# Where the next unit's residual products stand in TensorE's order: between the turned norm and the gate products, or behind the up products

## The chip, the cores and the metric

The kernel runs on the 8 cores of one Trainium2 chip. Each core computes two of the sixteen sequences with the same program, and the cores don't exchange data. The time is the device time of the slowest core in microseconds. Below, PE is TensorE, PEld its weight loads, ACT ScalarE, DVE VectorE, POOL GpSimd.

## The reference, cut to what matters

The model is two attention-and-feed-forward stages ahead (layer norms, a gated cross attention with a state-space convolution, a mixture of experts, a second cross attention), and then six layers of local attention with a feed-forward part. The change lies in the six layers, which are this loop over `DEPTH` = 6 for each sequence of 128 tokens by 128 features:

```python
def shift_tokens(t):
    a, s = jnp.split(t, 2, -1)
    s = jnp.pad(s, ((0, 0), (1, 0), (0, 0)))[:, :-1]
    return jnp.concatenate([a, s], -1)

def ffn_layer(x, g, bln, W1, b1, W2, b2):
    mu = x.mean(-1, keepdims=True)
    var = ((x - mu) ** 2).mean(-1, keepdims=True)
    xn = (x - mu) / jnp.sqrt(var + 1e-05) * g + bln
    hg = xn @ W1 + b1
    a, gate = jnp.split(hg, 2, -1)
    return a * jax.nn.gelu(gate, approximate=False) @ W2 + b2

for i in range(DEPTH):
    x = attn_layer(shift_tokens(x), Wqkv[i], q_scale[i], k_scale[i], Wo[i]) + x
    x = ffn_layer(shift_tokens(x), ln_g[i], ln_b[i], W1[i], b1[i], W2[i], b2[i]) + x
```

`attn_layer` has 16 heads of 64, normalises queries and keys, turns them by position, and lets each token see its own window of 32 and the one before.

## The kernel before

A unit is one layer of one of the core's two sequences: `UNITS` = 12, unit n belongs to sequence n mod 2 and layer n // 2. Units of the two sequences alternate, so that the attention of one unit overlaps the feed-forward part of the other. Unit n+2 is the next layer of unit n's sequence; it needs unit n's output.

Every engine has its own order of work, written out by hand: calls of small functions, one after the other, in each engine's block. There is no planner. Semaphores, kept in the dictionary `done`, carry a count for each kind of step; a wait for `done["xab"]` at n + 1 means that the step has been done for units 0 to n. Each engine works its list strictly in order, so a waiting instruction holds everything behind it.

The steps that matter here, with PE's order in the loop at L1204:

- `attended` (DVE, L1674) adds the attention's projection to the residual and gives `xa` (trace name x_attended). `shifted` (PE, L1077, L1078) brings the shifted form into PSUM, `moments_out` (DVE) takes mean and variance, `root_of_variance` (POOL, L655) the inverse root, `normed` (DVE, L1624) makes `xn`, `normed_turned` (PE, L1093) transposes it and `normed_out` (ACT, L1252) brings it to SBUF as `xnT`.
- `attended_kept` (POOL, L650) makes `xab`, which is `xa` plus the bias of the layer's last product (trace name x_attended_b). In POOL's order it stands straight ahead of the root for units 2 and later (L729), straight behind the root for unit 1 (L719), and for unit 0 behind the root, one addition of the turned keys and one pair of table products (`turned(1, 1, 1)` and `layer_tables(1, 1)`, L705 to L707).
- `gate_up` (PE, L947) and `linear_up` (PE, L953) are the two halves of the feed-forward part's first product. Between them stands `scores` (PE, L963 and L970) of the other sequence's unit. ACT does the gelu of the gate half (L1263), DVE multiplies the two (`gated`, L1632) in three parts and counts each one in `done["gate"]`.
- `maxima` (DVE, L1640), `exps` (ACT, L1284) and so on are the softmax of the other unit.
- `next_residual` (PE, L1084, L1085) writes `xab`, turned and shifted, into the PSUM tile `xT`, and `down_turned` (L985, L986) adds the down products of unit n on top of it. The sum is the turned and shifted input of unit n+2; ACT copies it to `xsT` (`x_out_turned`, L1272). In the trace the products show as passes of half the columns each: `next_residual` has four matmuls in a unit, `down_turned` twelve. The last two units have no next layer, and `next_residual` then only waits.
- `down` (PE, L995) is the same product in untransposed form.

`xT` is the first 128 columns of the PSUM bank that also takes the second half of the values, `v1`. `values_out` (ACT, L1246) empties that bank and counts in `done["vo1"]`.

Of the kernel before, what the change touches and what calls it, by code (L numbers as in the profile page):

```python
# [73 lines left out]
UNITS = B * DEPTH  # L74
# [102 lines left out]
def flamingo(nc, a, out):  # L177

    with ExitStack() as ctx:
# [3 lines left out]
        def sem(name):  # L183
            return ctx.enter_context(nc.semaphore(name))
# [158 lines left out]
        def blocks(p):  # L343
# [28 lines left out]
        done = {name: sem(name) for name in (  # L372
            "xsT", "kA", "kB", "qA", "qB", "ksqA", "ksqB", "qsqA", "qsqB", "kmA", "kmB", "qmA", "qmB", "kaddA", "kaddB", "qaddA", "qaddB", "ss",
# [116 lines left out]
        def weight(n, at, width):  # L490
            w = unit(n)[2]
            return WL[:, w, at:at + width]
# [249 lines left out]
        def _(pe):  # L742
# [192 lines left out]
            def array_kept_busy_last(step):  # L935

                pe.wait_ge(done["vo0"], UNITS)
                for _ in range(LAST_BUSY[step]):
                    pe.matmul(pC[:, 0, 0:128], zeros[:], zeros[:], start=True, stop=True)

            def gate_up(n):

                if n == UNITS - 1:
                    array_kept_busy_last("gate")
                pe.wait_ge(done["xnTo"], n + 1)
                for c in range(FC):
                    ins = pe.matmul(bank["hg"][:, 128 * c:128 * c + 128], weight(n, W_1 + FP + 128 * c, 128), xnT[:], start=True, stop=True)  # L947
                ins.then_inc(done["hg"], 1)

            def linear_up(n):  # L950

                for c in range(FC):
                    ins = pe.matmul(bank["ha"][:, 128 * c:128 * c + 128], weight(n, W_1 + 128 * c, 128), xnT[:], start=True, stop=True)  # L953
                ins.then_inc(done["ha"], 1)
# [25 lines left out]
            def down_turned(n):  # L980

                if n + B < UNITS:
                    for c in range(FC):
                        pe.wait_ge(done["gate"], FC * n + c + 1)
                        pe.matmul(bank["xT"][0:64], weight(n, W_2 + D * c, 64), mT[:, c, 1:T + 1], start=False, stop=(c == FC - 1), skip_group_check=True)  # L985
                        ins = pe.matmul(bank["xT"][64:128], weight(n, W_2 + D * c + 64, 64), mT[:, c, 0:T], start=False, stop=(c == FC - 1), skip_group_check=True)  # L986
                    ins.then_inc(done["zT"], 1)
# [24 lines left out]
            def values(n, j):  # L1012

                pe.wait_ge(done["newt" if j else "qmA" if n else "kmA"], n + 1)
                pe.matmul(bank[f"v{j}"], xsT[:], weight(n, W_QKV + 2 * INNER + 512 * j, 512), start=True, stop=True).then_inc(done[f"v{j}"], 1)  # L1015
# [12 lines left out]
            def norms_spread(n):  # L1028

                if n == 0:  # L1030
                    pe.wait_ge(done["vo1"], 1)
                for name, heads in (("qr", query_heads), ("kr", key_heads)):
                    for c in range(4):
                        if n:
                            at = slice(32 * c, 32 * c + 32)
                            ins = pe.matmul(spread(n, name)[:, c, :], heads[at, c, :], rnT[at, :], start=True, stop=True, tile_position=(32 * c, 0), skip_group_check=True)  # L1036
                        else:
                            ins = pe.matmul(spread(n, name)[:, c, :], heads[:, c, :], rnT[:], start=True, stop=True)
                    ins.then_inc(done[name], 1)

            def probs_turned(n, g):

                if n == UNITS - 1:
                    array_kept_busy_last(f"probs {LAST_GROUPS.index(g)}")
                pe.wait_ge(done[f"pm{g}"], n + 1)
                for i in range(4):
                    ins = pe.transpose(group(g)[:, 128 * i:128 * i + 128], prob[:, 4 * g + i, :], ident[:])  # L1047
                ins.then_inc(done[f"PT{g}"], 1)

            def outputs(n, j):  # L1050

                if n == UNITS - 1:
                    array_kept_busy_last(f"outputs {j}")
                if n == UNITS - 1:
                    pe.wait_ge(done[f"p{2 * j}"], n + 1)
                pe.wait_ge(done[f"p{2 * j + 1}"], n + 1)
                pe.wait_ge(done["km" + "BA"[j]], min(n + 2, UNITS))
                for h in range(8 * j, 8 * j + 8):
                    o, at = E * (h % 2), T * (h % 8 // 2)
                    ins = pe.matmul(bank[f"O{j}"][o:o + E, at:at + T], v[:, n % 2, E * h:E * h + E], probT[:, h, :], start=True, stop=True)  # L1060
                ins.then_inc(done[f"O{j}"], 1)

            def projected(n, j):

                if n == UNITS - 1:
                    array_kept_busy_last(f"projected {j}")
                pe.wait_ge(done[f"oT{j}"], n + 1)
                for c in range(4 * j, 4 * j + 4):
                    ins = pe.matmul(bank["y"], oT[:, c, :], weight(n, W_O + D * c, D), start=(c == 0), stop=(c == 7))  # L1069
                ins.then_inc(done[f"y{j}"], 1)  # L1070

            def shifted(n):

                if n == UNITS - 1:
                    array_kept_busy_last("shifted")
                pe.wait_ge(done["x1"], n + 1)
                pe.matmul(bank["sh"][:, 0:64], shift[:], xa[:, 64:128], start=True, stop=True)  # L1077
                pe.matmul(bank["sh"][:, 64:128], ident[:], xa[:, 0:64], start=True, stop=True).then_inc(done["sh"], 1)  # L1078

            def next_residual(n):  # L1080

                pe.wait_ge(done["xab"], n + 1)
                if n + B < UNITS:
                    pe.matmul(bank["xT"][0:64], xab[:, 0:64], ident[:], start=True, stop=False, skip_group_check=True)  # L1084
                    ins = pe.matmul(bank["xT"][64:128], xab[:, 64:128], shift[:], start=True, stop=False, skip_group_check=True)  # L1085
                    ins.then_inc(done["zx"], 1)

            def normed_turned(n):

                if n == UNITS - 1:  # L1090
                    array_kept_busy_last("normed")
                pe.wait_ge(done["xn"], n + 1)
                pe.transpose(bank["xnT"], xn[:], ident[:]).then_inc(done["xnT"], 1)  # L1093
# [110 lines left out]
            for h in range(3, UNITS + 3):  # L1204
                mid, old, late = h - 1, h - 2, h - 3
                if late < UNITS:
                    probs_turned(late, 3)
                    outputs(late, 0)
                    outputs(late, 1)
                    projected(late, 0)  # L1210
                    projected(late, 1)
                    shifted(late)
                if old < UNITS:
                    norms_spread(old)
                    values(old, 1)
                    values(old, 0)
                if late < UNITS:
                    normed_turned(late)
                    gate_up(late)
                if old < UNITS:  # L1220
                    scores(old)
                if late < UNITS:
                    linear_up(late)
                    next_residual(late)
                    down_turned(late)
                    down(late)
                if mid < UNITS:
                    rows_of(mid, 0, 1)
                    rows_of(mid, 0, 0)
                if old < UNITS:  # L1230
                    probs_turned(old, 2)
                if mid < UNITS:
                    rows_of(mid, 1, 1)
                    rows_of(mid, 1, 0)
                if old < UNITS:
                    probs_turned(old, 1)
                    probs_turned(old, 0)
                if mid < UNITS:
                    squares_summed(mid)
# [1084 lines left out]
```

## Time and profile before

| | |
|---|---|
| median of 3 runs | 437.78 us (437.4 to 437.84) |
| profiled execution, its own time | 436.5 us |
| its span, slowest core (core 5) | 434.5 us; the cores lie between 432.6 and 434.5 us |
| busy share of the span: PE, DVE, ACT, POOL | 81%, 64%, 61%, 41% |
| chain that ended last, by engine | PE 42%, ACT 20%, DVE 7%, issue 2% |

The span goes from a core's first to its last instruction; the time holds what lies around it too. A busy share is a mean over stages that are bound by different things. The chain that ended last follows the work back from the last instruction, at each step to what released it. Times of rows are microseconds from the span's start, and "idle before" in square brackets is the engine's idle time ahead of the row with what ended it.

### The profile page before, as it was taken

What the parts mean: (1) busy time and instruction counts of PE and PEld (TensorE: products, weight loads), DVE (VectorE), ACT (ScalarE), POOL (GpSimd) and SP (SyncE); (2) the same over time, 40 slices, a digit from 0 to 9 for tenths busy, and PEclk for the clock granted to TensorE, in tenths of its full rate; (3) what the DMA queues carried; (4) which work ended last, traced back from release to release, by engine and by line L of the source; (5) the groups of instructions that cost most, each with busy time, mean ns of one, the idle gap of its engine ahead of it and who ended that gap; (6) DMA issues with size and microseconds to landing.
All of it is one profiled execution on the core that took longest, in us unless ns stands there. A gap on an engine that the chain in (4) does not pass through costs nothing.

```text
span 434.5 us, 10177 instructions; the slowest of 8 cores (432.6 to 434.5 us)
## 1 busy us (share of the span) xinstructions
PE 353.2 (81%) x4046; PEld 286.4 (66%) x4046; DVE 279.4 (64%) x739; ACT 263.1 (61%) x819; POOL 176.9 (41%) x187
## 2 busy tenths in 40 slices
PE   0041887789888696999999999999999999999897
PEld 0020756479777475868686868686868686868686
DVE  0877759464464765667676757575757575757562
ACT  5932211237774413859595959595959595959572
POOL 0019201334125070675473737373735353544400
PEclk9999999589999977999999999999999999999999
DMA  4999000000000700000070007000700070000000
GB/s 104 293 317 351 24 0 1 2 0 2 1 2 8 242 2 2 2 2 2 2 249 2 2 2 249 2 2 2 248 3 2 2 243 10 2 2 2 2 7 8
DMA packets 4323, 25.99 MB, mean 60 GB/s; under 512 B 971, under 2 KB 2100, under 8 KB 3252
## 3 DMA queue, kind: packets, MB, share of 16 engines
q1 hardware_dynamic: 4276, 25.34, 17.9%
q8 instruction: 32, 0.52, 0.5%
q14 instruction: 15, 0.12, 0.1%
HBM read 25.21 MB, written 0.13 MB: 58 GB/s over the span
## 4 chain that ended last, share of the span: by engine, by line
PE 42%; ACT 20%; DVE 7%; issue 2%; POOLq 0%; POOL 0%; ACTq 0%
ACT arena L1284 13%; PE pAB L970 6%; PE pD L1060 6%; PE pD L1069 6%; PE pC L1015 6%; PE pC L1024 4%; ACT arena L1278 3%; PE pD L947 3%; DVE nm L1640 2%; PE pAB L1047 2%; PE pAB L1036 2%; PE pC L1009 1%; ACT xnT L1252 1%; PE pAB L885 1%; PE pD L1077 1%
## 5 line engine op out<-in xcount | busy, mean ns | idle before, releaser
L645 POOL TENSOR_TENSOR arena<-arena,rsum 128x512 f32<-128x512 f32 x44 | 45.7, 1040 | 94.3 <-DVE rsum L1654 94.3
L1284 ACT ACTIVATE arena<-pAB,nm 128x128 f32<-128x128 f32 x192 | 68.4, 393 | 9.8 <-DVE nm L1640 9.8
L639 POOL TENSOR_TENSOR arena<-arena 128x512 f32<-128x512 f32 x48 | 59.9, 1268 | 19.2 <-DVE arena L1580 19.2
L1640 DVE TENSOR_REDUCE nm<-pAB 128x4 f32<-128x512 f32 x48 | 31.5, 680 | 33.3 <-PE pAB L970 33.3
L1284 ACT ACTIVATION_READ_ACCUMULATOR arena<-pAB,nm 128x1 f32 x192 | 44.8, 233 | 0.0
L1246 ACT COPY arena<-pC 128x512 f32<-128x512 f32 x24 | 13.9, 578 | 36.3 <-PE pC L1015 36.3
L1580 DVE TENSOR_TENSOR arena<-pC,tables 128x1024 f32<-128x1024 f32 x26 | 30.6, 1219 | 5.7 <-ACT arena L1278 5.7
L747 PE MATMUL pAB<-ident_sb,XD 128*128 128x128 f32 x2 | 0.9, 445 | 36.3 <-DVE XD L174 36.3
L1580 DVE TENSOR_TENSOR arena<-pD,tables 128x1024 f32<-128x1024 f32 x22 | 25.9, 1221 | 4.6 <-ACT arena L1278 4.6
L1009 PE MATMUL pC<-xsT,WL 128*128 128x128 f32 x208 | 27.0, 286 | 1.5 <-ACT xsT L1272 1.5
L1047 PE MATMUL pAB<-ident_sb,arena 128*128 128x128 f32 x192 | 27.6, 276 | 0.2
L1292 ACT COPY arena<-pAB 128x512 f32<-128x512 f32 x46 | 26.0, 677 | 2.7 <-PE pAB L1047 1.7
L1009 PEld LDWEIGHTS pC<-xsT,WL 128*128 128x128 f32 x208 | 25.8, 201 | 2.3 <-ACT xsT L1272 1.2
L970 PE MATMUL pAB<-arena 32*128 32x128 f32 x768 | 26.1, 285 | 0.0
L970 PEld LDWEIGHTS pAB<-arena 32*128 32x128 f32 x768 | 23.8, 195 | 2.9 <-issue 2.9
L1060 PE MATMUL pD<-arena 128*64 128x128 f32 x384 | 25.4, 278 | 0.0
L1015 PE MATMUL pC<-WL,xsT 128*128 128x512 f32 x48 | 24.9, 639 | 0.0
L747 PEld LDWEIGHTS pAB<-ident_sb,XD 128*128 128x128 f32 x2 | 0.4, 180 | 37.1 <-issue 37.1
L1429 ACT ACTIVATE arena<-pD,CO 128x128 f32<-128x128 f32 x64 | 18.1, 367 | 10.8 <-PE pD L877 8.1
L1069 PE MATMUL pD<-WL,arena 128*128 128x128 f32 x192 | 24.6, 281 | 0.0
L1060 PEld LDWEIGHTS pD<-arena 128*64 128x64 f32 x384 | 20.8, 136 | 4.4 <-ACT arena L1292 2.6
L1069 PEld LDWEIGHTS pD<-WL,arena 128*128 128x128 f32 x192 | 22.3, 191 | 2.1 <-issue 2.1
(332 smaller groups left out, 880.1 us busy)
## 6 DMA issues: line engine op xcount, KB each, us to landing
WL<-w_l SPq DMA_DIRECT2D x6, 2624.0 KB, 11.5
arena<-mw SPq DMA_DIRECT2D x1, 2048.0 KB, 16.3
WL<-mw SPq DMA_DIRECT2D x1, 2048.0 KB, 22.0
W<-w SPq DMA_DIRECT2D x1, 972.0 KB
R<-r SPq DMA_DIRECT2D x1, 840.0 KB, 9.4
W<-w SPq DMA_DIRECT2D x1, 568.0 KB, 10.7
rope_sb<-rope SPq DMA_DIRECT2D x1, 384.0 KB
B<-l_b SPq DMA_DIRECT2D x1, 384.0 KB
```

The source lines that it names most:

```text
L639: pool.tensor_tensor(r[:, 4 * x + 1 + half, :], r[:, 4 * x + 1 + half, :], r[:, 4 * x + 3 * (1 - half), :], ALU.add).then_inc(done[f"{name ...
L645: pool.tensor_tensor(prob[:, in_group(g), :], prob[:, in_group(g), :], rsum[:, in_group(g)].unsqueeze(2).to_broadcast([T, 4, T]), ALU.mult ...
L970: ins = pe.matmul(group(g)[:, 128 * c:128 * c + 128], r[at, 1 + half, c, :], r[at, 5 + half, c, :], start=False, stop=(c == 3 and half == ...
L1009: ins = pe.matmul(rows(n, name)[:, 128 * c:128 * c + 128], weight(n, W_QKV + x * INNER + 512 * half + 128 * c, 128), xsT[:], start=True, s ...
L1015: pe.matmul(bank[f"v{j}"], xsT[:], weight(n, W_QKV + 2 * INNER + 512 * j, 512), start=True, stop=True).then_inc(done[f"v{j}"], 1)
L1047: ins = pe.transpose(group(g)[:, 128 * i:128 * i + 128], prob[:, 4 * g + i, :], ident[:])
L1060: ins = pe.matmul(bank[f"O{j}"][o:o + E, at:at + T], v[:, n % 2, E * h:E * h + E], probT[:, h, :], start=True, stop=True)
L1069: ins = pe.matmul(bank["y"], oT[:, c, :], weight(n, W_O + D * c, D), start=(c == 0), stop=(c == 7))
L1284: ins = act.activation(prob[:, h, :], group(g)[:, 128 * (h % 4):128 * (h % 4) + 128], ACT.Exp, bias=nm[:, h:h + 1], accum_out=psums[:, h:h ...
L1292: act.copy(probT[:, in_group(g), :], chunks(group(g))).then_inc(done[f"p{g}"], 1)
L1580: dve.tensor_tensor(out_, src, tab, ALU.mult).then_inc(done[f"{name}m{b}"], 1)
L1640: dve.tensor_reduce(nm[:, in_group(g)], chunks(group(g)), AX.X, ALU.max, negate=True).then_inc(done[f"neg{g}"], 1)
```

## The change

In `next_residual` a second wait is added, for the copy that empties the bank in which `xT` lies; in the loop the call moves from behind `linear_up` to between `normed_turned` and `gate_up`. The instructions stay the same. Nothing changes on the other engines.

```diff
@@ -1080,6 +1080,7 @@
             def next_residual(n):
 
                 pe.wait_ge(done["xab"], n + 1)
+                pe.wait_ge(done["vo1"], min(n + 2, UNITS))
                 if n + B < UNITS:
                     pe.matmul(bank["xT"][0:64], xab[:, 0:64], ident[:], start=True, stop=False, skip_group_check=True)
                     ins = pe.matmul(bank["xT"][64:128], xab[:, 64:128], shift[:], start=True, stop=False, skip_group_check=True)
@@ -1216,12 +1217,12 @@
                     values(old, 0)
                 if late < UNITS:
                     normed_turned(late)
+                    next_residual(late)
                     gate_up(late)
                 if old < UNITS:
                     scores(old)
                 if late < UNITS:
                     linear_up(late)
-                    next_residual(late)
                     down_turned(late)
                     down(late)
                 if mid < UNITS:
```

## Rows read from the trace of the kernel before

**Rows 1.** Spans of the cores: us from first to last instruction, mean granted clock.
```profile
core 4: 434.2 us, clock 0.972
core 5: 434.5 us, clock 0.969
```
**Rows 2.** Chain of waits, core 5, one unit of the loop: start, us, what.
```profile
250.42 0.30 DVE x_attended L1674
...
254.18 0.47 ACT xnT L1252
254.69 0.94 PE pD L947 x6
...
260.29 0.27 ACT xsT L1272
...
272.35 0.30 DVE x_attended L1674
```
**Rows 3.** Timeline of the same unit, core 5: start, us, engine, line, operation.
```profile
253.83 0.31 PE L1093 MATMUL pD<-ident_sb,xn 128*128 128x128 f32 x1
254.69 0.94 PE L947 MATMUL pD<-xnT,WL 128*128 128x128 f32 x6 [0.55 <-ACT xnT L1252]
...
258.78 0.32 PE L1084 MATMUL pC<-ident_sb,x_attended_b 128*64 128x128 f32 x1
...
258.94 0.27 PE L1084 MATMUL pC<-ident_sb,x_attended_b 128*64 128x128 f32 x1
...
259.29 0.13 PEld L985 LDWEIGHTS pC<-mT,WL 128*64 128x64 f32 x1 [0.32 <-DVE mT L1632]
```
**Rows 4.** Who waited for DVE's gated products (L1632), core 5: us in total, times.
```profile
  PEld pC L985: 3.2, 10
```
**Rows 5.** Timeline, core 5, POOL and ACT ahead of the gate products, unit of rows 2.
```profile
250.96 0.45 POOL L650 TENSOR_TENSOR x_attended_b<-x_attended,B 128x128 f32<-128x128 f32 x1
253.17 0.58 ACT L1246 COPY arena<-pC 128x512 f32<-128x512 f32 x1 [2.63 <-PE pC L1015]
```
**Rows 6.** Timeline, core 5, unit 0 (first of the loop): PE, POOL.
```profile
188.03 0.31 PE L1093 MATMUL pD<-ident_sb,xn 128*128 128x128 f32 x1
188.21 1.83 POOL L618 TENSOR_SCALAR tables<-rope_sb,LC 128x256 f32<-128x256 f32 x2
188.89 0.94 PE L947 MATMUL pD<-xnT,WL 128*128 128x128 f32 x6 [0.55 <-ACT xnT L1252]
...
190.00 0.46 POOL L650 TENSOR_TENSOR x_attended_b<-x_attended,B 128x128 f32<-128x128 f32 x1
190.12 2.07 PE L970 MATMUL pAB<-arena 32*128 32x128 f32 x64
```
**Rows 7.** Timeline, core 5, unit 1: POOL, PE.
```profile
208.91 0.46 POOL L650 TENSOR_TENSOR x_attended_b<-x_attended,B 128x128 f32<-128x128 f32 x1
209.97 0.31 PE L1093 MATMUL pD<-ident_sb,xn 128*128 128x128 f32 x1
```
**Rows 8.** Timeline, core 5, PE, ahead of the loop and near the end.
```profile
170.47 0.32 PE L977 MATMUL pC<-ident_sb,XD 128*64 128x128 f32 x1 [1.08 <-DVE XD L174]
171.90 3.58 PE L1009 MATMUL pC<-xsT,WL 128*128 128x128 f32 x16 [1.00 <-ACT xsT L1272]
175.28 2.09 PE L1009 MATMUL pD<-xsT,WL 128*128 128x128 f32 x16
413.43 0.91 PE L995 MATMUL pD<-WL,mT 128*128 128x128 f32 x6 [1.05 <-DVE mT L1632]
```
**Rows 9.** Core 5 by stretches: busy us of each engine, then PE's granted clock (PEclk).
```profile
172.00:175.50 3.50, 3.50 (x18) 3.50 (x19) 0.62 (x4) 2.65 (x16) 1.60 (x2) 0.52 0.00 0
412.00:420.00 8.00, 6.82 (x58) 6.29 (x56) 7.72 (x19) 6.40 (x33) 0.00 (x0) 1.00 0.03 9
```
**Rows 10.** Core 6, then core 4, the stretch ahead of the loop, same columns.
```profile
164.00:177.00 13.00, 9.42 (x125) 8.57 (x126) 8.14 (x19) 7.66 (x38) 3.83 (x5) 0.87 0.01 1
...
164.00:177.00 13.00, 10.30 (x115) 9.38 (x116) 6.35 (x16) 6.84 (x35) 3.65 (x4) 0.61 0.01 1
```

## The prediction

> **What bounds the kernel now.** I read the spans of the cores first [rows 1]: core 5 is the latest with 434.5 us, core 4 ends 0.3 us ahead of it, so a cost that falls on some cores alone can still set the time. Next the page's busy shares: PE leads with 81%, but no engine is full, so the order of waits decides and not one engine's rate. So I went to the chain of waits over one unit of the loop [rows 2]. It goes through PE from the attention products to the turned norm, through ACT's `xnT`, through the gate products and the other sequence's scores on PE, then through DVE's maxima, the exponentials on ACT, the copy `xsT`, and back to PE. The sum `x_attended` of two following units stands at 250.42 and 272.35: a unit takes 21.93 us, and there are no slack stretches in the chain. Two places are touched by the change, and the timeline shows both. Between the turned norm and the gate products PE is idle for 0.55 us, because ACT must bring `xnT` first [rows 3]. Behind the up products PE runs the four residual passes and then stands idle for 0.32 us, because DVE's first gated part is not there [rows 3]; that wait comes 10 times, 3.2 us in all, once in each of the ten units that have a next layer [rows 4].
>
> **What goes from behind the up products.** Four passes in ten units. They start at 258.78 and 258.94, two at a time, and the last ends at 259.21 [rows 3], so they take 0.43 us of PE from first start to last end. All of it lies in time in which PE waits anyway: the next weight load waits for DVE until 259.29. Without the passes that wait is 0.3 to 0.4 us longer and ends at the same moment, as DVE's first part waits for the up products, and these don't move against the gate products. Gain: 0. Its bounds: nothing, or at most the whole 0.43 us in each of ten units, 4.3 us, if the wait before L985 were not DVE's.
>
> **What comes in ahead of the gate products, in the steady units.** Both waits have ended by then: POOL's `xab` is finished at 250.96 + 0.45 = 251.41 and ACT's copy of the values at 253.17 + 0.58 = 253.75, and the turned norm starts on PE at 253.83 [rows 3, 5]. The turned norm ends at 254.14, the four residual passes take 0.43 us, so PE is through by 254.57. The gate products start at 254.69. The cover is ACT's `xnT` [rows 2]; it leaves 0.12 us. Cost: 0. If the cover were gone, it would be 0.43 us a unit. ACT, DVE and POOL get nothing new in their lists, and no DMA is issued in the moved step. Unit 1 has a shorter lead: its `xab` is finished at 208.91 + 0.46 = 209.37, and the turned norm is at 209.97 [rows 7]. It is covered by 0.6 us. Units 10 and 11 have only the waits, which are over by then.
>
> **Unit 0, where the new place turns into a wait.** Here POOL has one addition and a pair of table products ahead of `xab`. It is finished at 190.00 + 0.46 = 190.46. The turned norm starts on PE at 188.03, and the gate products start at 188.89 [rows 6]. In the old place, behind the up products, PE came to this wait only 258.78 - 254.69 = 4.09 us behind the first gate product, at 192.98 [rows 3, 6], and it cost nothing. In the new place PE stands from the turned norm's end, 188.34, until about 190.50. POOL can't be earlier: its table row starts at 188.21 straight behind the addition, and none of it waits for PE. Then the four passes: from first to second pair 0.16 us, and another 0.21 us until the next load, a little less than the 0.43 us to the last end. So the gate products start at 190.50 + 0.37 = 190.87 instead of 188.89: **+1.98 us**. Behind them in PE's list are the scores, the up and the down products, and all of them are in the chain or ahead of it. ACT's gelus, DVE's maxima and the exponentials wait for PE there, so nobody can work the delay off: the chain has no stretch in which it waits for something that doesn't come from it [rows 2]. Bounds: 190.50 - 188.89 = 1.61 us, if the passes lay wholly beside the gate loads, and 1.61 + 0.43 + 0.16 = 2.2 us.
>
> **What the idle stretch does to PE's clock.** PE stands for 2.15 us in one piece, and all eight cores do so at the same place of the program. Ahead of the loop this trace has two idle pieces of 1.08 and 1.00 us close together [rows 8], and behind them the 16 matmuls of L1009 took 3.58 us; the next 16 took 2.09. The granted clock was 0.52 from 172.0 to 175.5 [rows 9], so it was at the lower level of 1.2 GHz, where 2.4 is full speed. One idle piece of 1.05 us near the end [rows 8] left the clock at 1.00 [rows 9]. In the stretch from 164 to 177 every core lost clock: the least hit ones show a mean of 0.87, core 4 shows 0.61 [rows 10]. Our 2.15 us are as long as the two pieces together, so I expect a fall on most cores, and the work that comes then is gate products (0.94 us) and scores (2.07 us), both in the chain [rows 6]. Its price is that of L1009, 3.58 - 2.09 = 1.5 us for a core that falls. What counts is the latest core. If core 5 falls, it adds 1.5; if it is spared and core 4 falls, 434.2 + 1.5 - 434.5 = 1.2 [rows 1]. I take **+1.4 us**. Bounds: 0 (no late core falls) and 3.0 (two low stretches in a row, as core 4's 0.61 in rows 10 shows that they happen).
>
> The Trainium skill has this as "TensorE: Matmul & The Clock Gate", section "HAM oscillation — how this bites in real kernels": a PE that waits between bursts is throttled and starts the next burst at half speed. Its example has waits of 3 to 5 us. Read strictly by that example, a wait of 2.15 us might pass unpunished, and the sum would be the wait alone; by the falls in this trace, after pieces of about 1 us, it would not. I go with the trace and keep the other reading as a rival.
>
> **The sum.** The profiled execution took 436.5 us by its own time, 1.3 us below the median of the three runs, 437.78. Against its own time: 436.5 + 1.98 + 1.4 = 439.9. The two terms don't depend on that difference, so on the median: 437.78 + 3.4 = **441.2 us**, 0.8% slower.
>
> **The rivals.**
> - *The wait alone.* Unit 0 waits, but the clock stays up on the late cores. For it: the single piece of 1.05 us passed [rows 8], and whether a core falls seems to hang on where the idle time lies, as cores 6 and 4 differ over the same program [rows 10]. Against it: several late cores must all be spared. Time: 437.78 + 1.98 = 439.8.
> - *The wait and a longer fall.* A late core stays low twice as long: 437.78 + 1.98 + 3.0 = 442.8. Against it: behind the wait PE is busy without a pause for over 3 us.
> - *Faster: the residual passes were in PE's way.* If the passes ahead of L985 hold the down products and with them the copy `xsT`, the ten units each give up to 0.43 us: 437.78 + 1.98 - 4.3 = 435.5 without a fall. It decides from 0.2 us a unit, where ten units outweigh unit 0. For it: the copy comes at 260.29 and is in the chain [rows 2]. Against it: the load of L985 waits 0.32 us for DVE in all ten units [rows 4].
> - *The change doesn't do it: unit 0's wait is hidden.* It needs slack of 2 us behind unit 0's gate products, or an `xab` that comes early. The time would be that of before, 437.8. Nothing in the chain speaks for it.
>
> **How the numbers follow.** Wait and fall 0.62; wait alone 0.25; longer fall 0.04; faster 0.05; hidden 0.04. The predicted time is that of the first, 441.2. The range reaches down to the wait alone with its lower bound (437.78 + 1.61 = 439.4) and up to a fall at full price on the latest core with the longer wait (437.78 + 2.2 + 1.5 = 441.5), to which I add 0.5 us, as the runs of this kernel differ by 0.44 us: 439.4 to 442.0. It holds about 0.87 by the cases, less what I may have missed. Within 0.2% (0.9 us) is about what a measurement of this kernel can't tell from no change. Slower by more: 0.62 + 0.25 + 0.04 = 0.91; within: 0.04; faster: 0.05.
>
> **What would show it.** In the timeline of the changed kernel, unit 0's first L1084 stands at `xab`'s end (about 190.5 on core 5) with some 2.1 us of idle time ahead of it, ended by POOL's L650; in the other units L1084 follows L1093 with no wait, L947 still has a wait for `xnT` of 0.1 to 0.3 us, and L985 waits for DVE about 0.6 us instead of 0.32. A unit still takes 21.93 us. The granted clock, 1.00 from 176 us on in the stretches of before, dips behind 190 us on several cores, and L947 or L970 of unit 0 takes up to twice its time there. I am wrong if the unit's period moves by over 0.1 us, if PE in unit 0 waits under 1 us, or, in the second term, if no late core has the dip.

## The result, and the profile after

The changed kernel takes 441.6 us (median of 4 runs, 440.95 to 443.75) against 437.59 us before (4 runs, 437.31 to 437.84): ratio 1.010, 95% interval 1.0064 to 1.0137. It is slower by 4.0 us by the medians and by 4.4 us by the ratio, which is formed from the single runs and isn't the quotient of the medians. The time lies in the range of 439.4 to 442.0, 0.4 us over the predicted 441.2. Here and below, the ratios leave out the executions in a second, slower state, in which cores of one die run some per cent longer at a lower clock whatever the kernel.

The spans of the cores of the profiled execution, which was the slowest of the four with 443.75 us (us, mean granted clock):

```profile
core 0: 436.2 us, clock 0.933
core 1: 437.2 us, clock 0.925
core 2: 439.2 us, clock 0.926
core 3: 441.8 us, clock 0.957
core 4: 440.1 us, clock 0.965
core 5: 437.3 us, clock 0.973
core 6: 436.7 us, clock 0.973
core 7: 436.2 us, clock 0.973
```

In the profiled execution of before all cores ended within 1.9 us of each other; here they lie 5.6 us apart. That alone proves no second cost, as later executions of the kernel before have cores 2.0 to 6.1 us apart. The rows of unit 0 decide. The chain of waits of core 3, the slowest, through unit 0's place (start, us, what):

```profile
189.24 1.24 POOL arena L639
190.47 1.81 POOL tables L618 x2
192.28 0.43 POOL x_attended_b L650
192.71 0.04 issue
192.75 0.48 PE pC L1085
...
193.45 1.58 PE pD L947 x6
195.03 0.58 PE pAB L963 x10
195.61 3.73 PE pAB L970 x64
199.34 0.96 PE pD L953 x6
```

Before, the chain came to the gate products through ACT's `xnT`, in the unit of rows 2 and in unit 0 too (`xnT` at 188.38, gate products at 188.89 on core 5). In unit 0 it now comes through POOL: one addition, two table products, then `xab` (L650), and only then PE. That is the wait. The last three rows are the second cost: the gate products take 1.58 us in the chain and the scores 3.73, where before they took 0.94 us in the chain [rows 2] and 2.07 us on the timeline [rows 6].

The same place on PE's timeline, core 2 first, then core 3 and core 0 (the added line has moved the others: L1094 is the turned norm, L1085 the residual products; the number in brackets is the idle time before):

```profile
190.46 0.31 PE L1094 MATMUL pD<-ident_sb,xn 128*128 128x128 f32 x1
192.94 0.32 PE L1085 MATMUL pC<-ident_sb,x_attended_b 128*64 128x128 f32 x1 [2.17 <-POOL x_attended_b L650]
...
193.31 0.94 PE L947 MATMUL pD<-xnT,WL 128*128 128x128 f32 x6
...
194.54 2.07 PE L970 MATMUL pAB<-arena 32*128 32x128 f32 x64
...
192.75 0.48 PE L1085 MATMUL pC<-ident_sb,x_attended_b 128*64 128x128 f32 x1 [2.17 <-POOL x_attended_b L650]
...
193.38 1.65 PE L947 MATMUL pD<-xnT,WL 128*128 128x128 f32 x6
...
195.54 3.80 PE L970 MATMUL pAB<-arena 32*128 32x128 f32 x64
...
190.00 3.60 PE L970 MATMUL pAB<-arena 32*128 32x128 f32 x64
```

Every core waits the same 2.17 to 2.18 us. Core 2 runs on at full rate; core 3 has gate products and scores at half the rate, core 0 (last row) the scores. The stretch behind the wait (busy us of PE, PEld, DVE, ACT, POOL, then PE's granted clock), cores 1, 3 and 5 in this order:

```profile
192.50:199.50 7.00, 6.55 (x120) 5.75 (x105) 3.83 (x10) 6.71 (x28) 3.64 (x5) 1.00 0.01 4
...
192.50:199.50 7.00, 6.75 (x91) 5.53 (x92) 0.09 (x1) 2.84 (x6) 3.80 (x5) 0.51 0.01 2
...
192.50:199.50 7.00, 6.55 (x101) 5.96 (x94) 3.84 (x10) 5.64 (x26) 2.12 (x3) 0.92 0.01 4
```

The clock is 1.00 on core 1 and 0.51, the lower level of 1.2 GHz, on core 3. What it costs is best read from the step between two units, the start of DVE's sum `x_attended` in unit 0 and in unit 1. These are the rows of core 2, core 0 and core 3:

```profile
187.05 0.29 DVE L1675 TENSOR_TENSOR x_attended<-pD,XD 128x128 f32<-128x128 f32 x1 [0.43 <-PE pD L1069]
210.99 0.29 DVE L1675 TENSOR_TENSOR x_attended<-pD,XD 128x128 f32<-128x128 f32 x1 [0.43 <-PE pD L1069]
...
182.50 0.29 DVE L1675 TENSOR_TENSOR x_attended<-pD,XD 128x128 f32<-128x128 f32 x1 [0.43 <-PE pD L1069]
208.03 0.29 DVE L1675 TENSOR_TENSOR x_attended<-pD,XD 128x128 f32<-128x128 f32 x1 [0.43 <-PE pD L1069]
...
186.86 0.29 DVE L1675 TENSOR_TENSOR x_attended<-pD,XD 128x128 f32<-128x128 f32 x1 [0.48 <-PE pD L1069]
213.79 0.29 DVE L1675 TENSOR_TENSOR x_attended<-pD,XD 128x128 f32<-128x128 f32 x1 [0.43 <-PE pD L1069]
```

The steps are 23.94, 25.53 and 26.93 us; before, all eight cores had 21.93 to 21.95. So the wait alone costs 2.0 us, a short fall of the clock 1.5 us on top, a long one 3.0. Of the eight cores, two kept the clock (1 and 2), four fell for a short while (0, 5, 6, 7; steps of 25.4 to 25.5), two for a long one (3 and 4; 26.9 and 27.0). In the steady units nothing moved: the steps from unit 1 to unit 10 are 21.93 to 21.96 us as before. The step from unit 10 to unit 11 grew by 0.06 us, from 20.95 to 21.01.

A steady unit on core 3, with the turned norm, the residual products and the gate products, and then who waited for DVE's gated products (us in total, times), to be held against rows 4:

```profile
261.07 0.31 PE L1094 MATMUL pD<-ident_sb,xn 128*128 128x128 f32 x1
261.31 0.32 PE L1085 MATMUL pC<-ident_sb,x_attended_b 128*64 128x128 f32 x1
...
261.92 0.38 PE L947 MATMUL pD<-xnT,WL 128*128 128x128 f32 x1 [0.18 <-ACT xnT L1253]
...
  PEld pC L985: 6.4, 10
```

The residual products follow the turned norm without a wait, 0.18 us of the wait for `xnT` are left, and the weight load of L985 waits for DVE 0.64 us in each of ten units instead of 0.32.

Core 3 was slowest for another reason too. It had reached unit 0 late: 186.86 against 182.50 on core 0, both ahead of the changed place, by falls of the clock in the stages before (granted clock from 164 to 180 us 0.68 against 0.89). In this execution the slowest core is the one in which a late arrival and a long fall came together.

### The profile page after: what moved, and what is told of

It reads as the page before. It is cut to its first block, busy times and chain, and to the rows that moved or that the text cites. A ratio compares the mean times of both kernels' runs of the same rounds, so it can differ in the third digit from the quotient of the medians.

```text
span 441.8 us, 10187 instructions; the slowest of 8 cores (436.2 to 441.8 us)
## 1 busy us (share of the span) xinstructions
PE 355.5 (80%) x4046; PEld 288.5 (65%) x4046; DVE 279.1 (63%) x739; ACT 263.4 (60%) x819; POOL 176.9 (40%) x187
## 4 chain that ended last, share of the span: by engine, by line
PE 38%; ACT 20%; DVE 8%; issue 3%; POOL 2%; POOLq 0%; ACTq 0%
ACT arena L1285 14%; PE pAB L970 6%; PE pD L1060 5%; PE pD L1069 5%; PE pC L1015 5%; ACT arena L1279 3%; PE pC L1024 3%; PE pD L947 3%; DVE nm L1641 2%; PE pAB L1036 1%; PE pAB L1047 1%; ACT xnT L1253 1%; PE pAB L885 1%; PE pAB L963 1%; POOL arena L639 1%
## 5 line engine op out<-in xcount | busy, mean ns | idle before, releaser
L970 PE MATMUL pAB<-arena 32*128 32x128 f32 x768 | 27.6, 297 | 0.0
L970 PEld LDWEIGHTS pAB<-arena 32*128 32x128 f32 x768 | 25.1, 205 | 2.9 <-issue 2.9
```

What stands on the lines that cost most here:

```text
L970: ins = pe.matmul(group(g)[:, 128 * c:128 * c + 128], r[at, 1 + half, c, :], r[at, 5 + half, c, :], start=False, stop=(c == 3 and half == ...
```

## The experiments

In all of them the step from unit 0 to unit 1 is the main reading, since it leaves out what happened on a core before; "before" is the kernel before, run beside it on the same chip. Experiments that name the same time of before share its runs. Steps and rows are of one profiled execution with its eight cores, times of all the runs.

**Unit 0 back in the old place.** The rest of the change stays.

```diff
                     normed_turned(late)
-                    next_residual(late)
+                    if late:
+                        next_residual(late)
                     gate_up(late)
...
                     linear_up(late)
+                    if not late:
+                        next_residual(late)
                     down_turned(late)
```

> The changed kernel, but unit 0 has its residual products in the old place; units 1 to 11 keep the new one. Theory (all of the cost is unit 0's wait for xab and the fall of the clock behind it): the time of before, 437.6 us (437.2 to 438.0); on every core the step from unit 0 to unit 1 (statistics to statistics) is 21.94 us again and no clock falls behind 180 us. Rival A (the new place costs in every unit, through the copy of the values or the cover of xnT): stays at 440 us or more. Rival B (the moved passes freed PE in ten units and unit 0 hid it): faster than before by over 1 us.

Measured: 437.6 us against 437.96 before, ratio 0.9999 (0.9981 to 1.0018). All eight steps are 21.93 to 21.95 us. Both rivals fall: in units 1 to 11 the new place gains nothing and costs nothing that the time shows; only the 0.06 us between units 10 and 11 stay (21.01 us). The whole 4 us is unit 0.

**POOL makes unit 0's `xab` ahead of the root.**

```diff
+            attended_kept(0)
             root_of_variance(0)
             turned(1, 1, 1)
             layer_tables(1, 1)
-            attended_kept(0)
```

> The changed kernel, with POOL making xab of unit 0 ahead of the root instead of behind the addition and the table products; POOL is idle there for 2.5 us. Theory: PE's wait in unit 0 is gone, the step from unit 0 to unit 1 is 21.9 us and the time that of before, 437.6 us (437.2 to 438.0). Rival (the cost is the place in PE's list, not POOL's order): stays at 441 us. A gain over before of more than 0.3 us would say that the new place has a value of its own, which I don't expect.

Measured: 436.88 us against 437.96, ratio 0.9995 (0.9974 to 1.0016); all steps 21.93 to 21.95 us. POOL's row shows where it went (core 0; start, us, and the idle time before in brackets):

```profile
184.93 0.46 POOL L650 TENSOR_TENSOR x_attended_b<-x_attended,B 128x128 f32<-128x128 f32 x1 [1.05 <-DVE x_attended L1675]
186.39 0.55 POOL L655 TENSOR_TENSOR mv<-mv,minus_half 128x1 f32<-128x1 f32 x1 [1.00 <-DVE mv L1684]
...
188.83 0.94 PE L947 MATMUL pD<-xnT,WL 128*128 128x128 f32 x6 [0.18 <-ACT xnT L1253]
```

It lies in the idle time ahead of the root, where it costs nothing, and the gate products of unit 0 wait for `xnT` again. So the cause is POOL's order together with PE's place, not either one. The median is 1.1 us below before's, but the interval reaches both sides of 1: a value of the new place isn't shown.

**The wait kept, the array busy in it.** Eight products of zeros into the bank of the gate products, which is free until they come. The output is unchanged.

```diff
                     normed_turned(late)
+                    if not late:
+                        for _ in range(8):
+                            pe.matmul(pD[:, 1, 0:128], zeros[:], zeros[:], start=True, stop=True)
                     next_residual(late)
```

> The changed kernel, with eight products of zeros into a free bank between the turned norm and the residual products of unit 0, about 1.9 us of PE: PE still waits for xab, but the array is not idle. Theory (two costs, the wait of 2.0 us and the fall of the clock): the clock stays at full speed behind 186 us on every core, the step from unit 0 to unit 1 is 23.9 us on all eight, and the time is 439.6 us (439.2 to 440.2). Rival (the time above 2 us in the changed kernel comes from elsewhere, the fall does no harm or is not set off by the idle PE): 441.2 us or more, with steps of 25.4 and 26.9 us on some cores.

Measured: 439.29 us against 437.96, ratio 1.0040 (1.0023 to 1.0058). All eight steps are 23.92 to 23.95 us. PE's timeline on core 0 (L1222 is the zeros):

```profile
186.16 1.95 PE L1222 MATMUL pD<-zeros 128*128 128x128 f32 x16
188.50 0.32 PE L1085 MATMUL pC<-ident_sb,x_attended_b 128*64 128x128 f32 x1 [0.39 <-POOL x_attended_b L650]
...
188.87 0.94 PE L947 MATMUL pD<-xnT,WL 128*128 128x128 f32 x6
...
190.10 2.07 PE L970 MATMUL pAB<-arena 32*128 32x128 f32 x64
```

PE is held as long as before, to the end of `xab`, but idle for 0.39 us only. The granted clock from 186 to 200 us is 1.00 on all eight cores. This parts the two costs: the wait is worth 2.0 us in the step (1.3 us in the time by the medians, 1.8 by the ratio), and the fall is set off by the idle array in it.

**`xab` between the addition and the table products.** A short wait instead of a long one.

```diff
             root_of_variance(0)
             turned(1, 1, 1)
-            layer_tables(1, 1)
             attended_kept(0)
+            layer_tables(1, 1)
```

> The changed kernel, with xab of unit 0 between POOL's addition and the table products, 1.8 us earlier. Theory: xab is finished about 0.35 us behind the turned norm's end, the four passes then take 0.37 us, so the gate products start 0.2 us late (xnT covers the rest), and an idle piece that short sets off no fall: 437.8 us (437.5 to 438.2), step from unit 0 to unit 1 of 22.1 to 22.2 us. Rival (any wait of PE there makes the clock fall): steps of 23.6 us on several cores and 439 us or more.

Measured: 437.9 us against 437.96, ratio 1.0000 (0.998 to 1.002). All eight steps are 22.11 to 22.13 us, so the loss is 0.18 us, and there is no fall. On core 4:

```profile
187.25 0.45 POOL L650 TENSOR_TENSOR x_attended_b<-x_attended,B 128x128 f32<-128x128 f32 x1
187.76 0.32 PE L1085 MATMUL pC<-ident_sb,x_attended_b 128*64 128x128 f32 x1 [0.35 <-POOL x_attended_b L650]
...
188.12 0.94 PE L947 MATMUL pD<-xnT,WL 128*128 128x128 f32 x6
```

From `xab`'s end, 187.70, to the gate products are 0.42 us. The prediction's way of reckoning the end of the wait, `xab`'s end and the four passes, holds at this length too.

**The changed kernel again.**

> The changed kernel once more, beside the kernel before and the other runs of this chip. Theory: the wait (2.0 us) on every core and a fall of the clock behind it on most, 1.5 us each or 3.0 for the long ones: 441.2 us (440.5 to 442.2), steps from unit 0 to unit 1 of 23.9, 25.4 or 26.9 us. Rival (the profiled execution of the changed kernel was an odd one and the fall is rare): about 439.7 us, steps of 23.9 us on nearly all cores.

Measured: 440.17 us against 437.71, ratio 1.0068 (1.0041 to 1.0096); the profiled execution took 440.34. Its steps are 23.93 to 23.94 us on four cores and 25.40 to 25.44 on the other four, none longer. The loss, 2.5 us by the medians and 3.0 by the ratio, was smaller than in the first comparison. The time lies below the range that I wrote, 1.0 us under 441.2, and nearer to the rival's 439.7; the steps decide against the rival all the same, since half of the cores fell. No core had a long fall here. The two slowest cores:

```profile
core 5: 438.4 us, clock 0.922
core 6: 438.2 us, clock 0.961
```

Core 6 fell behind the wait; core 5, the slowest, did not, but had come late into unit 0. So the price of the second term depends on whether the late cores are among those that fall, and it is not a constant.

**A longer wait.** `xab` of unit 0 stands behind one more call of POOL's table products.

```diff
             layer_tables(1, 1)
-            attended_kept(0)
             later_tables(0)
+            attended_kept(0)
```

> The changed kernel, with xab of unit 0 behind one more pair of POOL's table products, 1.8 us later. Theory: all of it is wait, step from unit 0 to unit 1 of at least 21.95 + 2.0 + 1.8 = 25.75 us, and with an idle piece of 4 us every core's clock falls: 27.2 us or more on all eight, time 437.7 + 3.8 + 1.5 to 3.0 = 443.0 to 444.8 us. Rival (the delay is not passed on one to one, some slack behind unit 0 takes it up): steps under 25.5 us on the cores without a fall, and under 442 us.

Measured: 443.53 us against 437.71, ratio 1.0129 (1.0096 to 1.0161). The steps are 27.20 to 27.24 us on four cores, 27.97 to 28.03 on three, 28.36 on one. All eight cores fell. From core 3, the turned norm, the residual products with the idle time before them, and the gate products:

```profile
184.72 0.31 PE L1094 MATMUL pD<-ident_sb,xn 128*128 128x128 f32 x1
188.99 0.48 PE L1085 MATMUL pC<-ident_sb,x_attended_b 128*64 128x128 f32 x1 [3.96 <-POOL x_attended_b L650]
...
189.62 1.65 PE L947 MATMUL pD<-xnT,WL 128*128 128x128 f32 x6
```

21.94 + 2.0 + 1.8 = 25.7 us is the old step and the wait; the rest is the clock. It is 1.5 us on the four cores with a short fall and 2.3 to 2.6 us on the four with a long one (granted clock from 186 to 200 us 0.88 and 0.76), less than the 3.0 us of a long fall in the changed kernel. The delay is passed on one to one, and nothing behind unit 0 takes any of it up.

**The residual products twice, in the new place** (with `xab` ahead of the root) **and in the old place** (the kernel before). The second pair writes the same values again. Both have this edit in `next_residual`:

```diff
+                    for _ in range(2):
-                    pe.matmul(bank["xT"][0:64], xab[:, 0:64], ident[:], start=True, stop=False, skip_group_check=True)
-                    ins = pe.matmul(bank["xT"][64:128], xab[:, 64:128], shift[:], start=True, stop=False, skip_group_check=True)
+                        pe.matmul(bank["xT"][0:64], xab[:, 0:64], ident[:], start=True, stop=False, skip_group_check=True)
+                        ins = pe.matmul(bank["xT"][64:128], xab[:, 64:128], shift[:], start=True, stop=False, skip_group_check=True)
```

> Unit 0's xab ahead of the root and the new place everywhere, but with the pair of residual products issued twice (the second writes the same over the first). It measures the cover of the new place. Theory: the second pair takes 0.27 us, the wait for xnT ahead of the gate products leaves 0.18 us and the weight load behind it a little, so a unit takes 21.95 to 22.05 us and the time is 437.7 to 438.7 us. Rival (the products are paid in the new place, and the old place paid them too): 0.27 us in each of ten units, period 22.2 us, 440.4 us.

Measured: 437.44 us against 437.71, ratio 1.0004 (0.9986 to 1.0022); a unit takes 21.93 to 21.97 us.

> The kernel before, with the pair of residual products issued twice in the old place. It measures the cover of the old place. Theory: DVE's first gated part holds the down products anyway, the second pair takes 0.27 us of the wait of 0.32 to 0.45 us, so a unit still takes 21.93 to 22.0 us and the time is that of before, 437.7 us (437.2 to 438.4). Rival (the passes in the old place are in PE's way, so the move should have gained): 0.27 us in each of ten units, period 22.2 us, 440.4 us.

Measured: 438.42 us against 437.35, ratio 1.0012 (0.9989 to 1.0035); a unit takes 21.93 to 21.97 us, but for one step of 22.18 on one core. The time is at the upper edge of what I wrote, but 440.4 us would be a ratio of 1.007, which the interval excludes. Each place covers even twice the work. In the old place the second pair uses up the wait for DVE: L985 shows none on any core, where before it showed 0.32 us. In the new place, core 5 has the second pair at 254.76 and 254.87 and the gate products at 255.11, without a wait shown before them:

```profile
254.49 0.32 PE L1086 MATMUL pC<-ident_sb,x_attended_b 128*64 128x128 f32 x1
...
254.87 0.27 PE L1086 MATMUL pC<-ident_sb,x_attended_b 128*64 128x128 f32 x1
...
255.11 0.94 PE L947 MATMUL pD<-xnT,WL 128*128 128x128 f32 x6
```

So with two pairs the cover is just used up in both places. A gain of 0.27 us a unit, which the move could have had if PE were the bound, was never there.

**Idle pieces ahead of the loop filled.** The same remedy as in unit 0, in the kernel before, at the places whose idle pieces carried the prediction's second term [rows 8].

```diff
+            array_kept_busy(3, 2, 14)
             squares_summed(0)
...
             x1_projected(1)
+            array_filled(4)
             scores(0)
+            array_filled(4)
             next_turned(1)
+            array_filled(4)
             rows_of(1, 0, 0)
```

`array_filled(n)` is n products of zeros into `pD[:, 0, 0:128]`.

> The kernel before with the old place, and with products of zeros into free banks in four idle pieces of PE ahead of the loop (14 ahead of the sums of unit 0's squares, 4 each ahead of unit 0's scores, unit 1's turned input and unit 1's rows). If falls of the clock behind short idle pieces are what the changed kernel pays in unit 0, then the same falls are paid by both kernels ahead of the loop, and go here: the first statistics of unit 0 at 182 us or less on all eight cores instead of 182.4 to 186.7, granted clock 1.00 from 153 to 180 us, time 434.0 us (432.5 to 435.5), under both kernels. Rival (the falls there are hidden behind other engines, or the fillers themselves are in the way): 437.5 us or more.

Measured: 435.86 us against 437.71, ratio 0.9962 (0.9944 to 0.9979). It is faster than before by 1.8 us and faster than the changed kernel. On core 0 the scores and unit 1's rows, which on core 5 of before took 3.32 us (from 166.07) and 3.58 us [rows 8]:

```profile
149.41 3.29 PE L784 MATMUL pAB<-zeros 128*128 128x128 f32 x28
...
166.00 2.07 PE L975 MATMUL pAB<-arena 32*128 32x128 f32 x64
168.00 1.16 PE L789 MATMUL pD<-zeros 128*128 128x128 f32 x8
...
170.57 2.05 PE L1014 MATMUL pC<-xsT,WL 128*128 128x128 f32 x16
```

From 145 to 180 us seven cores show a granted clock of 1.00 and one 0.95; before, the eight showed 0.80 to 0.90. Unit 0's statistics come at 182.1 to 184.3 us (before: 183.7 to 185.7), not at 182 or less on all eight, and the time is 0.4 us above the upper edge of what I wrote. What keeps five cores late is not settled; one had its fall at 158 us, and two had low stretches between 91 and 99 us, where nothing was filled.

## Why the prediction was right, and where it wasn't

*The wait in unit 0.* Right in its place, its releaser and its size. PE's idle time before the residual products was written as 2.15 us and is 2.17; the gate products were to be 1.98 us late, and the cores without a fall show 23.94 - 21.94 = 2.0 us. The reading that gave it was POOL's order for unit 0 against the start of the gate products [rows 6], in a unit that differs from all the others.

*No gain behind the up products.* Right. A unit's step didn't move, and the first two experiments and the doubled pairs show why. The size is right too: the weight load of L985 was to wait for DVE about 0.6 us instead of 0.32 and waits 0.64 in each of the ten units. The time that the passes took has gone over into waiting, as the prediction says.

*No cost ahead of the gate products in the steady units.* Right: 0.18 us of wait for `xnT` are left, where the prediction gave 0.1 to 0.3. A step that failed, if by little, is that units 10 and 11 cost nothing: the step between them is 0.06 us longer. In unit 10 the new place holds only waits, and in the chain of the kernel with the short wait 0.14 us of issue lie between `xnT` and the gate products there, against 0.04 before. What the issue consists of is not settled.

*The fall of the clock.* Its mechanism was right, and so were its prices: 1.5 us for a short fall and 3.0 for a long one are what the steps of the changed kernel show. It hit 6 of 8 cores in the first profiled execution and 4 of 8 in the second, "most cores" only in the first. The size of the term for the time was taken from the wrong spread. I took one execution's order of late cores, 434.5 and 434.2, as if it were the kernel's. It changes from execution to execution, because the falls ahead of the loop are drawn anew too: in the kernels without fillers there, the statistics of unit 0 started between 182.1 and 189.4 us on the profiled cores. By the medians the first comparison gave 4.0 - 2.0 = 2.0 us for the term and the second 2.5 - 2.0 = 0.5, by the ratios 2.4 and 1.0, against 1.4 predicted. So it is partly luck that the first median came within 0.4 us of 441.2; that of the second is 440.17.

The long fall was a rival with 0.04. It was seen on 2 of the 16 cores, one of them the slowest of the slowest execution, 443.75 us, and on 4 of 8 behind the longer wait. The reason given against it, that PE is busy without a pause behind the wait, doesn't hold: core 3 had PE busy for 6.75 of the 7.00 us from 192.5, at a clock of 0.51. The bound of 3.0 us was also read too low from its own row. A mean of 0.61 over 13 us [rows 10] means about 10 us at half the clock, three times the stretch of rows 9 and not two. No core went beyond 3.0 us here. Which cores fall, and for how long, these runs don't settle.

The reading by the Trainium skill's example, in "TensorE: Matmul & The Clock Gate", section "HAM oscillation — how this bites in real kernels", was kept as a rival: waits of 3 to 5 us throttle, so 2.17 us might not. The trace disagrees with that reading. After 2.17 us of idleness 10 of 16 cores fell, after 3.96 us 8 of 8, after 0.39 or 0.35 us none of 16. The mechanism of the page, an idle array that starts its next burst slowly, is what the filled wait shows.

## What to carry to other kernels

Before moving a step to an earlier place on a strictly ordered engine, check its producer in the first and the last rounds, not only in the steady ones: here eleven units of twelve were all but indifferent, and the one in which POOL's order is another paid for all. A wait of TensorE ahead of work in the chain can be paid twice, once as idle time and once as a lower clock behind it: a delay of 2.0 us cost up to 5.0. Products of zeros in the wait took the second part away here, and they are worth trying wherever short idle pieces of TensorE lie ahead of work in the chain.

## What I had not expected of the hardware

A wait of the same length, at the same place of the same program, left the clock alone on 6 cores of 16, cost 1.5 us on 8 and 3.0 us on 2. Falls ahead of the loop differ from core to core in the same way, and with a time that is the slowest core's this widens the spread: the kernel before ran between 437.31 and 437.84 us in the first comparison and between 435.7 and 440.1 us in the later ones, so a single profiled execution says little about which core is late.
